# One-hots of the slot inversion in eight pieces, and the decoding moved to the ninth item

**Profile.** How to read it: one execution, slowest core, us unless ns; L and a number is a source line. 1 busy time by engine, 2 the same in 40 slices (tenths; PEclk the granted TensorE clock), 3 DMA queues, 4 the chain that set the end, 5 groups by cost and what they waited for, 6 DMA issues and landing times. The chain is left out here.

```text
span 1832.2 us, 42786 instructions
## 1 busy us (share of the span) xinstructions
PE 1572.6 (86%) x14180; PEld 1223.0 (67%) x14181; DVE 1251.9 (68%) x4483; ACT 848.7 (46%) x1624; POOL 906.3 (49%) x1260
## 2 busy tenths in 40 slices
PE   2778799999994789999989999988268899999996
PEld 2667698988882445555555555555257799998895
DVE  6887433333359489999999999999968533333356
ACT  3666544444445444444444444444454344444442
POOL 1215444444335567777777777777310244444310
PEclk9988899999995899999999999999569999999998
DMA  9600222223237399999999999999425112122136
GB/s 186 240 1 30 70 94 101 94 86 107 89 96 213 88 228 237 242 238 235 233 227 234 242 241 236 234 234 226 122 82 224 30 61 66 60 63 62 54 116 175
DMA packets 207176, 270.15 MB, mean 147 GB/s; under 512 B 78448, under 2 KB 185456, under 8 KB 202672
## 3 DMA queue, kind: packets, MB, share of 16 engines
q1 hardware_dynamic: 191744, 226.00, 46.8%
q0 software_dynamic: 15280, 42.24, 7.5%
HBM read 147.86 MB, written 120.32 MB: 146 GB/s over the span
## 5 line engine op out<-in xcount | busy, mean ns | idle before, releaser
L592 PE MATMUL psum<-work,expert_weights 128*128 128x256 f16 (+1 forms) x5280 | 593.5, 270 | 28.1 <-DVE work L1072 16.5
L592 PEld LDWEIGHTS psum<-work,expert_weights 128*128 (+1 forms) x5280 | 497.0, 99 | 92.8 <-issue 20.2
L1422 PE MATMUL psum<-gate_weights,work 128*128 128x272 f16 (+1 forms) x3840 | 481.7, 270 | 7.0 <-POOL work L1705 3.7
L1422 PEld LDWEIGHTS psum<-gate_weights,work 128*128 128x128 f16 x3840 | 314.8, 98 | 120.6 <-issue 62.8
L1072 DVE SCALAR_TENSOR_TENSOR work<-work,psum 128x512 f32<-128x512 f32 (+1 forms) x220 | 143.5, 652 | 325.0 <-ACT work L814 324.4
L1182 POOL DMA_INDIRECT work<-token_rows,tokens_of_slots x142 | 140.5, 989 | 359.9 <-PE psum L513 250.9
L1777 DVE TENSOR_REDUCE work<-psum 128x8 bf16<-128x136 f32 x1024 | 294.9, 291 | 26.0 <-PE psum L1422 26.0
L607 PE MATMUL psum<-expert_weights,work 128*128 (+1 forms) x2472 | 306.0, 273 | 4.0 <-DVE work L1079 2.3
L1079 DVE TENSOR_TENSOR work<-work 128x512 f16<-128x512 f32 (+1 forms) x220 | 158.6, 721 | 163.4 <-ACT work L821 163.4
L814 ACT ACTIVATE work<-psum 128x512 f32<-128x512 f32 (+1 forms) x220 | 124.8, 567 | 313.5 <-PE psum L592 307.9
L607 PEld LDWEIGHTS psum<-expert_weights,work 128*128 128x128 f16 x2472 | 235.2, 98 | 32.5 <-issue 5.5
(11 more groups left out here) (197 smaller groups left out, 1521.7 us busy)
## 6 DMA issues: line engine op xcount, KB each, us to landing
gates<-expert_weights SPq DMA_DIRECT2D x128, 576.0 KB, 6.5
expert_weights<-gates SPq DMA_DIRECT2D x128, 576.0 KB, 7.1
work<-expert_outputs SPq DMA_DIRECT2D x64, 256.0 KB, 3.4
expert_weights<-in_w SPq DMA_DIRECT2D x18, 512.0 KB, 10.7
split_weights<-expert_weights SPq DMA_DIRECT2D x18, 512.0 KB, 2.7
expert_weights<-split_weights SPq DMA_DIRECT2D x1, 9216.0 KB, 36.9
token_rows<-gate_weights SPq DMA_DIRECT2D x2, 4096.0 KB, 14.6
expert_weights<-in_W_a POOLq DMA_DIRECT2D x17, 256.0 KB, 4.3
```

The lines of the kernel that those rows point to most:

```text
L592: last = pe.matmul(ps[:, h, c * ITEM:c * ITEM + width], g.wf[:, bass.ds(wbase + off, P)], xt[par][:, lx, k, 0:width], start=(i == 0), stop ...
L1422: last = pe.matmul(out, left[:, l, k], right[r][:, k], start=(i == 0), stop=(i == 5))
```

**Starting point.**

- time, median of 3 runs: 1832.88 us (1830.75 to 1833.24)
- the profiled execution: 1833.91 us, span 1832.2 us
- TensorE busy: 1572.6 us (86%)
- VectorE busy: 1251.9 us (68%)
- ScalarE busy: 848.7 us (46%)
- GpSimd busy: 906.3 us (49%)
- TensorE's granted clock, 96 to 110 us: 0.76
- the same, 110 to 120, 120 to 130, 130 to 140 us: 0.91, 0.91, 0.94
- the same, 140 to 150, 150 to 160, 160 to 170 us: 0.72, 0.83, 1.00

**Task.**

```python
def ffn(x, router_w, experts_bias, w1, w3, w2, sw1, sw3, sw2):     # E = 8 experts, top K = 2, D = 256, H = 512
    xf = x.reshape(-1, 256)                                        # 4096 tokens
    shared_out = (silu(xf @ sw1) * (xf @ sw3)) @ sw2
    logits = xf @ router_w.T + experts_bias
    rw, sel = top_k(logits, 2)
    rw = softmax(rw)
    cw = (one_hot(sel, 8) * rw[..., None]).sum(axis=1)
    eo = silu(einsum('td,edh->teh', xf, w1)) * einsum('td,edh->teh', xf, w3)
    return einsum('te,teh,ehd->td', cw, eo, w2) + shared_out

x = x + 0.5 * ffn(layernorm(x), ...)
x = x + attention(layernorm(x), ...)
x = x + 0.5 * ffn(layernorm(x), ...)
```

**Modification.** The one-hots are cut into eight pieces, two for each of the items three to six: the first eight lane one-hots behind the first half, the other eight and the tile one-hots behind the second half. TensorE counts one block behind each of the items four to seven; the decoding stands between the halves of item eight. Items seven, eight and nine are taken out of the loops to make room for this. GpSimd's wait for the counting moves from ahead of part 7 to ahead of part 9. The second feed-forward part keeps its order.

```diff
--- before.py
+++ after.py
@@ -633,11 +633,16 @@
             item(2, 0, ws, ws, lambda: shared_rows(3, 3), nothing)
             for n in range(3, 7):
                 item(n, n % 2, ws, ws, lambda: shared_rows(n + 1, n + 1), lambda: pe.wait_ge(y_sh, n - 2))
-                if n in (4, 5):
+                if first and n >= 4:
+                    tokens_of_slots(n - 4)
+                elif n in (4, 5):
                     tokens_of_slots(2 * (n - 4))
                     tokens_of_slots(2 * (n - 4) + 1)
             if early > 8:
-                with pe.Fori(0, (early - 8) // 2) as q:
+                item(7, 1, ws, ws, lambda: shared_rows(8, 8), lambda: pe.wait_ge(y_sh, 5))
+                tokens_of_slots(3)
+                item(8, 0, ws, ws, lambda: shared_rows(9, 9), lambda: pe.wait_ge(y_sh, 6))
+                with pe.Fori(1, (early - 8) // 2) as q:
                     m, n = 2 * q + 7, 2 * q + 8
 
                     item(m, 1, ws, ws, lambda: shared_rows(m + 1, m + 1), lambda: pe.wait_ge(y_sh, m - 2))
@@ -1037,13 +1042,15 @@
                 then(dve.tensor_scalar(slot_a, slot_a, 12582912.0, None, ALU.subtract))
                 then(dve.scalar_tensor_tensor(out=slot_b, in0=slot_a, scalar=-float(P), in1=slot_f, op0=ALU.mult, op1=ALU.add))
 
-            def one_hots(c):
-                if c >= 2:
+            def one_hots(c, parts=(0, 1)):
+                if c >= 2 and 0 in parts:
                     dve.wait_ge(inv_ok, c - 1)
-                for n in range(CHUNK):
+                for n in range(parts[0] * CHUNK // 2, parts[-1] * CHUNK // 2 + CHUNK // 2):
                     j = c * CHUNK + n
                     dve.tensor_scalar(lane_hot[c % 2][:, n], g.lanes, slot_b[:, j:j + 1],
                                       g.token[:, j % TILES:j % TILES + 1], ALU.is_equal, ALU.mult)
+                if parts[-1] == 0:
+                    return
                 dve.tensor_tensor(tile_hot[c % 2], g.lanes[:, 0:SLOT_TILES].unsqueeze(1).broadcast_to((P, CHUNK, SLOT_TILES)),
                                   slot_a[:, c * CHUNK:(c + 1) * CHUNK].unsqueeze(2).broadcast_to((P, CHUNK, SLOT_TILES)),
                                   ALU.is_equal).then_inc(hots_ok, 1)
@@ -1105,13 +1112,20 @@
             item(1, 1, 0, (counts, slots))
             places()
             item(2, 0, 1, (tiles, shares))
-            item(3, 1, 2, (lambda: one_hots(0), lambda: one_hots(1)))
-            item(4, 0, 3, (None, lambda: one_hots(2)))
-            item(5, 1, 4, (lambda: one_hots(3), decode))
-            item(6, 0, 5)
-            item(7, 1, 6)
+            if first:
+                for n in range(3, 7):
+                    item(n, n % 2, n - 1, (lambda: one_hots(n - 3, (0,)), lambda: one_hots(n - 3, (1,))))
+                item(7, 1, 6)
+                item(8, 0, 7, (decode, None))
+                item(9, 1, 8)
+            else:
+                item(3, 1, 2, (lambda: one_hots(0), lambda: one_hots(1)))
+                item(4, 0, 3, (None, lambda: one_hots(2)))
+                item(5, 1, 4, (lambda: one_hots(3), decode))
+                item(6, 0, 5)
+                item(7, 1, 6)
             if early > 8:
-                with dve.Fori(4, early // 2) as q:
+                with dve.Fori(5, early // 2) as q:
                     item(2 * q, 0, 2 * q - 1)
                     item(2 * q + 1, 1, 2 * q)
             item(early, 0, early - 1)
@@ -1171,7 +1185,7 @@
                 for n in range(n_shared):
                     loading.shared_low(pool, n)
                 for i in range(n_whole * n_shared):
-                    if i == 7:
+                    if i == 9:
                         pool.wait_ge(inv_ok, PAIRS // CHUNK)
                     part_low(i)
```

**Effect.** The edit hardly moved the run time (-0.33%).

The kernel with the change takes 1827.31 us (median of 9 runs, 1825.74 to 1828.65), the kernel before 1833.24 us beside it (1830.58 to 1835.01). The ratio is 0.9967, with a 95% interval of 0.9958 to 0.9975: faster by 0.33%. The profiled execution has a span of 1825.6 us where before had 1832.2.

What follows compares the result with a forecast made beforehand. VectorE was taken to bound the kernel where the change acts, the gate to set the end. Part eighteen at 174.5 instead of 177.09 lets some 2.5 us through, giving 1830.4 us, range 1825.5 to 1835.

Steps and rivals of the forecast that it cites:

- a change within 0.2%: Whole kernel: the time stays within 0.2% of the kernel before; chance 0.48.
- a faster kernel: Whole kernel: faster than the kernel before by over 0.2%; chance 0.35.
- the forecast gain of 2.5 us: At the gate before the sparse items: only some 2.5 us of the smoother stretch comes through.
- VectorE bounds items three to five: Items three to six before: VectorE bounds, 46.7 us for three items, four one-hot blocks and the decoding.
- The four items with one-hots: Items three to six on VectorE: 6.0 and 5.0 us each, 44 us together, ending near 152.
- The 6.0: VectorE's own work per item, collisions with GpSimd included: (46.7 - 20 - 8.9) / 3, about 6.0 us.
- Item seven: Ends near 159; ScalarE's scaling for expert two waits some 6 us for three subtractions, mostly behind TensorE's lead.
- The decoding: Moved to item eight, at about 162 to 170, again meeting GpSimd's backlog, now about six subtractions.
- The eighteenth part: Weight part after the decoding and item eight's second half: 170 plus about 4.5 gives 174.5, where before had 177.09.
- 31.3 us: Kernel before: the chain from the eighteenth part's start at 177.09 to 208.40 at the gate.
- only a part of the gain comes through the gate: Gate before the sparse items: some 2.5 us comes through, the rest becomes a longer wait there.
- the strongest way to a slower kernel: Decoding collides with the longer backlog throughout, part eighteen comes after 181, time 1837 us; slower had chance 0.17.

**Why the change gained, and where the prediction missed.**

**The main cause.** In the kernel before, VectorE's decoding stood at the end of item five, right behind the counting that also let GpSimd go. The two ran into each other: the decoding took 8.9 us instead of 2.5, at a point where TensorE had no lead left over VectorE (it had waited 6.07 us for the last one-hots at 141.69, and waited 3.19 us again at 155.74, until VectorE was through with the decoding), and everything behind it came late, GpSimd's last weight parts too, which open the gate to the sparse items. The change takes the decoding away from there, and TensorE's first sparse item starts at 203.87 instead of 208.40. In the timeline of the kernel before, TensorE's two waits and three stretched operations of the decoding:

```profile
141.69 1.14 PE L558 MATMUL psum<-gate_weights,work 128*128 128x71 f16 x16 [6.07 <-DVE gate_weights L1047]
...
147.71 2.02 DVE L1057 TENSOR_SCALAR gate_weights<-work 128x71 f32<-128x71 f32 x1
...
149.76 2.05 DVE L1058 CAST tokens_of_slots<-gate_weights 128x71 uint32<-128x71 f32 x1
...
151.85 2.08 DVE L1061 SCALAR_TENSOR_TENSOR work<-work,places_of_unused_slots 128x71 f32<-128x71 f32 x1
...
155.74 4.46 PE L592 MATMUL psum<-work,expert_weights 128*128 128x256 f16 x24 [3.19 <-DVE work L1072]
```

With the decoding alone moved to item eight, and the one-hots left as they were, the kernel took 1828.31 us (ratio 0.9974) and started its sparse items 5.4 us earlier, counted from item three. With neither moved, but GpSimd held until the decoding was done, it took 1828.27 us (0.9971) and started them 4.7 us earlier; TensorE's hole from 130 to 140 us stayed there (busy for 4.43 of 10 us, 4.46 before), so filling it is not needed for such a gain. With the one-hots spread, GpSimd's wait moved as in the change and the decoding left right behind the counting, it took 1826.26 us (0.9975) and started them 4.5 us earlier, though that decoding lasted 11.0 us. The whole change: 5.0 us earlier, ratio 0.9967. So either part reaches the gain of the whole within the intervals, and they do not add up. How much of the change's gain belongs to which part can't be told apart for that reason. Moving GpSimd's wait from part 7 to part 9 was not run by itself.

**What became of VectorE's lead.** At item seven VectorE was 12.95 us ahead, counted from item three in both kernels. Most of that is work put off: the kernel before had its 8.9 us of decoding behind it by then, so 4.06 us are more than that. At item nine, with the decoding done in both, 4.13 us were left. In between item seven took 10.86 us where before had 7.43, since ScalarE waited 3.30 us for GpSimd's backlog, which is longer now (eight subtractions in 18.08 us, five in 10.92 before), and item eight took 13.70 where before had 8.31, with a decoding of 5.8 us in it. When GpSimd's wait was moved from ahead of weight part 9 to ahead of part 12, ScalarE's wait vanished and the sparse items started 6.1 us earlier than in the kernel before, 1.2 more than in after. When GpSimd was also held until the decoding was done, VectorE reached item nine another 3.9 us earlier, but the sparse items started 4.35 us later: GpSimd's own queue had become the longest way to the gate.

**The prediction's range and sign.** The forecast was 1830.4 us in a range of 1825.5 to 1835; 1827.31 lies inside. It held a change within 0.2% for likelier (0.48) than a faster kernel (0.35), and the kernel is 0.33% faster: the forecast gain of 2.5 us was less than half of the some 6 us measured.

**The steps, one by one.**
- That VectorE bounds items three to five and TensorE starves there was right: in the 10 us from 130 TensorE was busy for 4.46 us before and 9.14 after, and its granted clock rose from 0.94 to 1.00.
- The four items with one-hots were put at 44 us, as 6.0 of own work and 5.0 of one-hots each. They took 40.73: 11.93, 10.02, 9.39 and 9.39. The 6.0 was an average over three items of the kernel before. It held a block of one-hots that took 5.55 us where the others took 3.65, and a remainder that took 2.67 us beside GpSimd's backlog where it otherwise takes 0.69. In items five and six of the kernel after GpSimd stood still, and an item's own work was about 4.3 beside the 5.1 of one-hots (1.87, 1.87 and 1.33). This is one mis-sized term.
- Item seven was put at about 7 us, with a wait of ScalarE for GpSimd of some 6 us that TensorE's lead would mostly hide. The wait was 3.30, but it was not hidden: VectorE stood for 4.08 us behind it and TensorE for 2.50, and item seven took 10.86.
- The decoding was put at 162 to 170 and ran from 164.39 to 170.16. It took 5.8 us and not 8, since GpSimd's backlog ended in the midst of it. That its end was met is luck: the four items and the decoding were 3.3 and 2.2 us shorter than forecast, and item seven was some 4 us longer.
- The eighteenth part was put at 174.5 and came at 173.62. From there to the gate 31.3 us were carried over from the kernel before; it was 30.25. The parts add up: 2.59 forecast, 0.88 for the earlier part and 1.06 for the shorter chain make the 4.53 at the gate.
- That only a part of the gain comes through the gate, and the rest becomes a longer wait there, was mis-sized most. TensorE was through with the items ahead of the gate 5.1 us earlier (194.03 against 199.11), its wait there grew only from 9.29 to 9.84 us, and the sparse items began 4.53 us earlier: nearly all came through.
- Named as the strongest way to a slower kernel was a longer backlog that collides with the decoding throughout. The collision came true with the decoding moved right behind the counting (11.0 us), but the eighteenth part came at 173.60 and not after 181 as feared, and that kernel was faster than before: GpSimd worked off its backlog during that decoding, and ScalarE's wait for it was gone.

**What stays open.** The first sparse item accounts for 4.53 us of the 6.6 between the two spans. By the first multiplication of the scan in the attention part the difference is 5.3 us (648.2 and 642.9), by its last 5.6, and the rest comes in the second feed-forward part. The change does not touch the order of these parts. In the seven traces the time from the first sparse item to the end of the span lies between 1619.9 and 1625.9 us, with that order in all of them, so 2.1 us are within the scatter, and no run here gives them a cause.

**What to carry to other kernels.**

Work that an engine does once, between repeated items, costs by where it stands: at the event that also released GpSimd's backlog the decoding took 8.9 and 11.0 us, and 2.5 with GpSimd silent. A longer operation can still cost little, if it hides another wait: the decoding of 11.0 us brought VectorE to item nine only 0.95 us later than the changed kernel's of 5.8 (66.24 and 65.29 us behind item three). Before spreading such work, look for the one collision that a moved wait would undo: here one changed wait was worth as much as the whole re-ordering. And when several engines feed a gate, follow the one that comes last to it (here GpSimd's queue of subtractions and gathers) with every variant, because two cures of the same delay do not add up.

**What the runs showed of the hardware.**

Some of VectorE's small operations are held up beside a GpSimd subtraction, each by up to about the length of that subtraction. The 128x71 TENSOR_SCALAR from SBUF to SBUF (L1064) took 2.01 us beside GpSimd's subtractions of 2.13 us, and the same operation 0.20 us with GpSimd silent; the CAST behind it took 2.04 and 0.20. Operations with PSUM as an input kept their time in the same backlog: the TENSOR_SCALAR of L1069 took 0.23 us in between two stretched ones, and the 128x512 multiplication with one input in PSUM 0.67 to 0.69 us throughout. Eight lane one-hots took 1.87 us alone and 3.74 us where one subtraction began behind their start (115.78 and 116.00).

The Trainium skill, page "SBUF — State Buffer", section "Who interferes with whom", says that a VectorE instruction with two SBUF inputs contends with a GpSimd instruction that reads SBUF. Of the two-port modes, which copies, casts and tensor-scalar operations can enter, the same section of the Trainium skill says that they contend with GpSimd, and that whoever issues first has the shared ports for the whole instruction while the other is blocked. The trace agrees by its sizes: 2.01 to 2.08 us against one subtraction of 2.13, and no stretch for operations that read PSUM. Which mode an operation ran in no trace here shows.
